# Attention stage of a macaron layer: the first three roots move from GpSimd to VectorE, and its first steps and the fetches are reordered

**Trace summary.** How to read it: one execution, slowest core, us unless ns; L and a number is a source line. 1 busy time by engine, 2 the same in 40 slices (tenths; PEclk the granted TensorE clock), 3 DMA queues, 4 the chain that set the end, 5 groups by cost and what they waited for, 6 DMA issues and landing times. The chain is left out here.

```text
span 719.7 us, 11109 instructions
## 1 busy us (share of the span) xinstructions
PE 537.8 (75%) x2977; PEld 406.7 (57%) x2977; DVE 383.2 (53%) x1191; ACT 297.3 (41%) x758; POOL 412.9 (57%) x432
## 2 busy tenths in 40 slices
PE   3989889896146889998579987767767869999800
PEld 3834678784034677777356654555333448888600
DVE  5774434443226899875833332248874426655505
ACT  4745434443034467664013442213554325555400
POOL 5213777772777877110157777635777617777750
PEclk9999999999555999999689999877688999999955
DMA  8260445553111111024412112152111423333229
GB/s 229 75 194 20 109 127 159 159 143 103 40 44 45 44 49 45 15 85 129 98 33 52 53 48 53 44 194 87 50 52 53 112 63 101 103 108 102 78 68 319
DMA packets 69221, 66.28 MB, mean 92 GB/s; under 512 B 14405, under 2 KB 56522, under 8 KB 69162
## 3 DMA queue, kind: packets, MB, share of 16 engines
q1 hardware_dynamic: 56442, 40.99, 19.8%
q0 software_dynamic: 11712, 24.12, 11.8%
q10 hardware_dynamic: 1008, 0.47, 0.3%
HBM read 36.71 MB, written 28.82 MB: 91 GB/s over the span
## 5 line engine op out<-in xcount | busy, mean ns | idle before, releaser
L2055 POOL DMA_INDIRECT ffn_pairs<-ffn_out,ffn_target x79 | 79.8, 1010 | 41.5 <-ACT ffn_out L2135 20.4
L868 POOL DMA_INDIRECT ffn_rows<-norm_rows,core_gather_id x79 | 79.9, 1012 | 39.1 <-issue 22.5
L316 POOL DMA_INDIRECT attn_back<-ffn_out_rows,core_back_slot x64 | 64.6, 1009 | 30.9 <-issue 18.4
L1772 POOL DMA_INDIRECT expert_rows<-front_norm,front_slot_int x64 | 63.7, 995 | 25.6 <-issue 18.9
L1625 ACT ACTIVATE moe_hid<-moe_hid_ps,core_b 128x320 f32<-128x320 f32 x64 | 33.1, 528 | 51.5 <-PE moe_hid_ps L1603 51.0
L1533 POOL DMA_INDIRECT moe_rows<-moe_rows,core_gather_id x40 | 38.6, 966 | 24.9 <-POOLq L642 13.0
L965 DVE TENSOR_TENSOR ffn_hid<-ffn_gate,ffn_gu_ps 128x256 f32<-128x256 f32 (+1 forms) x40 | 16.7, 418 | 67.5 <-ACT ffn_gate L946 67.3
L1543 POOL DMA_INDIRECT moe_pairs<-moe_out,core_scatter_id x40 | 39.8, 995 | 15.4 <-issue 11.3
L2158 DVE TENSOR_TENSOR ffn_hid<-ffn_gate,ffn_gu_ps 128x256 f32<-128x256 f32 (+1 forms) x40 | 16.7, 418 | 55.3 <-ACT ffn_gate L2126 55.3
L896 PE MATMUL ffn_gu_ps<-core_gate_up,ffn_rows_t 128*128 x158 | 41.7, 387 | 0.0
L2081 PE MATMUL ffn_gu_ps<-core_gate_up,ffn_rows_t 128*128 x158 | 41.0, 382 | 0.3 <-ACT ffn_rows_t L2119 0.3
(11 more groups left out here) (302 smaller groups left out, 1414.7 us busy)
## 6 DMA issues: line engine op xcount, KB each, us to landing
phase_rows<-expert_rows SPq DMA_DIRECT2D x77, 65.0 KB
ffn_out_rows<-ffn_out SPq DMA_DIRECT2D x39, 128.0 KB
core_moe_w<-in_w SPq DMA_DIRECT2D x8, 512.0 KB
moe_pairs<-core_zero SPq DMA_DIRECT2D x4, 1024.0 KB, 5.6
mixture_pair<-moe_pairs SPq DMA_DIRECT2D x8, 512.0 KB, 4.2
core_x<-in_x SPq DMA_DIRECT2D x8, 256.0 KB, 5.3
norm_rows<-front_norm SPq DMA_DIRECT2D x8, 256.0 KB, 2.0
core_gate_up<-in_gate_up SPq DMA_DIRECT2D x1, 2048.0 KB, 8.4
```

The costliest lines, as they stand in the source:

```text
L316: pool.indirect_dma_start(out=self.got[j % self.depth][:, k, b, :], out_offset=None, in_=self.rows, in_offset=bass.IndirectOffsetOnAxis(ap ...
L868: pool.indirect_dma_start(out=rows[i % ring][:, h, :], out_offset=None, in_=core.norm_rows, in_offset=bass.IndirectOffsetOnAxis(ap=core.ga ...
L1772: pool.indirect_dma_start(out=core.expert_rows, out_offset=bass.IndirectOffsetOnAxis(ap=slot_int[:, j, g:g + 1], axis=0), in_=norm[j % rin ...
L2055: pool.indirect_dma_start(out=core.ffn_pairs, out_offset=bass.IndirectOffsetOnAxis(ap=target[:, n:n + 1], axis=0), in_=out[q % deep][:, h, ...
```

**Timings so far.**

| what | before |
|---|---|
| time, median of 3 | 716.12 us (715.94 to 717.33) |
| the profiled execution's own time | 721.51 us |
| its span | 719.7 us |
| busy: PE, DVE, ACT, POOL | 537.8, 383.2, 297.3, 412.9 us |
| mean granted PE clock | 0.884 |
| L316, fetches of the attention stage | 64 x 1009 ns, 64.6 us busy |
| L328, row sums of the attention stage | 64 x 347 ns, 18.3 us busy, 27.7 us of idle time before them |

**Computes.**

```python
x = x + 0.5 * ffn(layernorm(x))                       # 2 of 16 experts a token
x = x + attn(layernorm(x))
x = x + 0.5 * ffn(layernorm(x))

def attn(x):                                          # x is normed here
    x = x + attention(rmsnorm(x, norm1_scale))
    return x + moe(rmsnorm(x, norm2_scale))           # 2 of 8 experts a token

def attention(x):                                     # 16 heads of 8, chunks of 64 tokens
    q, k = phi(rope(x @ Wq + bq)), phi(rope(x @ Wk + bk))   # phi(x) = elu(x) + 1
    S, Z = S + k^T v, Z + sum(k)                      # chunk after chunk
    return (sigmoid(x @ Wg + bg) * (q S) / (q Z)) @ Wo + bo
```

**Patch.** The roots of steps 0 to 2 are taken by DVE itself, from a bit-shifted guess and three Newton steps. In the iterations i = -1 and 0, DVE does the second half of the rotary, the rope and the feature map of step i+1, an iteration sooner than the loop did. The row sums wait for the first and the second row of a token by two semaphores. On POOL the fetches stand ahead of the second norm's power and of the root; none of the next steps' goes out before the root in steps 0 to 2, eight in steps 3 to 7. PE gets three groups of products whose results nobody reads: 80 ahead of the loop, 12 at two places in the first iterations.

```diff
+STEPS_EARLY = 2
+ROOTS_EARLY = 3
-ATTENTION_AHEAD = (3, 5, 5, 7, 8, 8, 8, 8)
+ATTENTION_AHEAD = (0, 0, 0, 8, 8, 8, 8, 8)
...
     def add(self, nc, vec, x, j):
-        vec.wait_ge(self.arrived[j % self.depth], 16 * 2 * BATCH * (j // self.depth + 1))
         for k, done in enumerate((self.half, self.used)):
+            vec.wait_ge(self.arrived[j % self.depth][k], 16 * BATCH * (j // self.depth + 1))
...
         def _(pool):
             for i in range(first, end):
+                j = i + 2
+                if within(j):
+                    back.gather_until(pool, 2 * BATCH * (j + 1) + ATTENTION_AHEAD[min(j, len(ATTENTION_AHEAD) - 1)])
                 j = i - 3
                 if within(j):
                     pool.wait_ge(sig["sums_ready"], j + 1)
                     pool.tensor_tensor(rms2[:, j, :], sum_sq[:], half[:, 0:BATCH], ALU.pow).then_inc(sig["rms2_ready"], 1)
                 j = i + 2
-                if within(j):
-                    back.gather_until(pool, 2 * BATCH * (j + 1) + ATTENTION_AHEAD[min(j, len(ATTENTION_AHEAD) - 1)])
-                    pool.wait_ge(sig["stats_ready"], j + 1)
+                if ROOTS_EARLY <= j < S:
+                    pool.wait_ge(sig["stats_ready"], j + 1 - ROOTS_EARLY)
...
+            def early_roots(j):
+                if j >= 2:
+                    vec.wait_ge(sig["ln_ready"], j - 1)
+                v = var_pair[j % 2][:]
+                link(nc.vector.tensor_single_scalar(halved[:], v.bitcast(I32), 1, ALU.arith_shift_right))
+                link(nc.vector.tensor_scalar(guess[:], halved[:], -1.0, RSQRT_GUESS, ALU.mult, ALU.add))
+                y = guess[:].bitcast(F32)
+                for n in range(3):
+                    link(nc.vector.tensor_tensor(newton[:], y, y, ALU.mult))
+                    link(nc.vector.scalar_tensor_tensor(newton[:], newton[:], -0.5, v, ALU.mult, ALU.mult))
+                    into = root_pair[j % 2][:] if n == 2 else root[:]
+                    link(nc.vector.scalar_tensor_tensor(into, newton[:], 1.5, y, ALU.add, ALU.mult))
+                    y = root[:]
+                nc.vector.tensor_tensor(offset_pair[j % 2][:], spread(neg_mean[:], 2, inner=False), root_pair[j % 2][:], ALU.mult
+                                        ).then_inc(sig["rms1_ready"], 1)
...
             for i in range(first, end):
-                if within(i):
+                if STEPS_EARLY <= i < S:
                     rotary(i, 1)
...
-                if within(i - 1):
+                if max(STEPS_EARLY, 1) <= i <= S:
                     state_after(i - 1, 1)
...
+                if STEPS_EARLY <= i < S:
+                    feature_map(i)
...
                 if within(i + 1):
                     rotary(i + 1, 0)
+                ahead = 0 <= i + 1 < STEPS_EARLY
+                if ahead:
+                    if i >= 0:
+                        state_after(i, 0)
+                    rotary(i + 1, 1)
+                    rope(i + 1)
                 if within(i + 3):
                     back.add(nc, vec, core.x[:, :, i + 3, :], i + 3)
-                if within(i):
+                if within(i) and not ahead:
                     state_after(i, 0)
                 if within(i + 3):
                     measure(i + 3)
+                    if i + 3 < ROOTS_EARLY:
+                        early_roots(i + 3)
+                if ahead:
+                    if i >= 0:
+                        state_after(i, 1)
+                    feature_map(i + 1)
...
             pe.wait_ge(sig["folded"], 1)
+            idle_products(nc, core, num_ps[:, 1, :], 80)
...
+                if i == 0:
+                    idle_products(nc, core, num_ps[:, 1, :], 12)
...
+                if i in (-1, 0):
+                    idle_products(nc, core, num_ps[:, 1, :], 12)
```

**Outcome.** The edit saved 0.9% of the run time.

The changed kernel takes 710.17 us (median of four runs, 708.23 to 712.03) against 716.04 us (four runs, 715.94 to 717.33). The ratio is 0.991, with a 95% interval of 0.9884 to 0.9936, which is 4.6 to 8.3 us. Its profiled execution took 708.23 us, its span is 706.5 us, its mean granted PE clock 0.916.

What follows compares the result with a forecast made beforehand. The prediction took GpSimd's row fetches, then VectorE at about 14 us a step, to bound the kernel. About 10 us gained at the fifth row sum, less about 1 us for TensorE waits, gave 707.0 us, range 702.5 to 712.0.

Steps and rivals of the forecast that it cites:

- row fetches and GpSimd's roots hold the fill of the attention stage: First attention steps: a fetch about every 1.25 us, each root adding 1.69 us on GpSimd; VectorE waits 27.4 us for rows.
- VectorE's work the steps behind it: Attention steps from the fifth row sum on: VectorE is the limit, at about 14 us a step.
- ScalarE's wait for offsets: Attention stage: ScalarE waits 31.1 us for GpSimd's offsets, read as showing that row fetches hold the kernel.
- The sum: First attention steps, added step by step: fourth row sum near 226 us, fifth near 235.5 instead of 245.47, about 10 us.
- 1 us for VectorE waiting on TensorE in the early steps: Early attention steps: deduction from the gain for VectorE waiting on TensorE's round trips, about 1 us.
- the strongest way to the other side: Second-norm power behind eight fetches holds ScalarE; early rotary stalls VectorE: 12 us lost against 10, 718 us; slower 0.09.
- A Newton root: First three roots on VectorE: eleven dependent small operations, 2 to 2.5 us each, mostly in idle time.
- let the early steps fill VectorE's waits: First two attention steps: rotary, rope and state done early let VectorE fill its waits for rows; no separate size.
- the sum in whole time: Whole kernel: about 10 us at the fifth row sum less about 1 us, following stages starting earlier by the same amount.

**Why the prediction was right.**

Main cause of the outcome: three pairs of inverse roots left GpSimd, the engine that issues the row fetches (before, 3.09 us passed from a fetch to the next across a root, where it is 1.25 us without one), and the fetches that feed the first steps went out without a break, forty of them ahead of GpSimd's first root. With the roots put back on GpSimd, as many fetches ahead of each as before, and all the rest of the change kept, the kernel took as long as before (ratio 0.9998, 0.9964 to 1.0033), and its attention stage 161.64 us instead of 155.03. Of these 6.6 us, 4.4 were there at the fifth row sum; the other 2.2 were lost further on, at the second norm's power, which the change puts behind eight fetches. The other way round, the kernel before with the split wait alone (a token's two rows awaited by two semaphores) had a stage of 159.95 us, and with the VectorE roots and the new fetch order added one of 155.13: 4.8 us. No run parts the roots from the fetch order, but the numbers 0, 0, 0 of the order stand for no root once the roots are gone, since GpSimd then has nothing but fetches in these steps; and the second norm's power, which the fetches also passed, first comes at 254 us, behind the fifth row sum. The second cause is the split wait, which alone took the stage from 162.08 us, the shorter of two traces of the kernel before, to 159.95. The first steps done an iteration sooner and the unread products on TensorE together are worth 0.1 us (155.13 us without both, 155.03 with both), one trace of each.

- That row fetches and GpSimd's roots hold the fill of the attention stage, and VectorE's work the steps behind it, was right. VectorE's wait for rows fell from 27.4 to 10.3 us, and the steps keep their 13.8 us in both kernels. ScalarE's wait for offsets, 31.1 us, which the prediction read as a second sign of this, went down only to 29.8 us, since 21.0 and 20.4 us of it are the wait for the very first offsets.
- The sum placed the fourth row sum near 226 us and the fifth near 235.5, on the time line of the first trace of the kernel before. Measured from the stage's start and put on that line they came at 226.0 and 236.2 us. The fifth is 9.2 us sooner; 10 were forecast. That it came this near is in part luck: the first trace's fifth sum lies 1.4 us behind that of a second trace of the same kernel, taken later, against which the gain at the fifth sum is 7.8 us.
- Of these 9.2 us, 8.5 stay by the last logits (163.50 to 155.03 us). The prediction set aside 1 us for VectorE waiting on TensorE in the early steps. VectorE did wait for projections there, 3.2 us in two waits where before it had none, but ahead of the fifth sum, so that is already in the 9.2. Most of the 0.8 us behind the fifth sum went another way. The second norm's power behind eight fetches held ScalarE for 1.6 us in two waits and the fourth feature map for 0.59 us, which is the mechanism named as the strongest way to the other side. It cost little here, and 2.83 us in one step when the roots were back on GpSimd.
- A Newton root was sized at 2 to 2.5 us; it measured 2.3 to 2.5 us with its offsets, longer than the 1.97 us that power and offsets take on GpSimd. For elementwise additions, multiplications and maxima the Trainium skill ("GPSIMD Engine Reference", section "Engine selection") names VectorE and puts GpSimd at about twice the time where there are two inputs. The one such operation that both engines do here, the offsets' multiplication (128x8), took 0.17 us on VectorE and 0.20 us on GpSimd, so not twice the time at this size. The root itself is eleven operations on VectorE against one on GpSimd, and there VectorE was the slower. The move paid all the same: behind the first root on VectorE and the half sum that follows it, VectorE still stood 3.75 us for rows.
- The share of the parts was wrong. The prediction let the early steps fill VectorE's waits and gave the split wait no term. With nothing but the early steps put back, the stage took 155.15 us, so they only reorder work that VectorE has to do anyway; the split wait was worth 2.1 us.
- The predicted 707.0 us is 3.2 us below the measured 710.2. The mis-sized term is the sum in whole time: 9 us forecast, 7.0 to 8.5 us in the stage by the two traces of the kernel before, 5.9 us (4.6 to 8.3) in the times. The 7.0 us lie within the interval of the times, the 8.5 us just outside it, and the unchanged stages alone summed to between 549.9 and 557.6 us in eight traces. Whether the change also makes a later stage a little longer stays open; none of the runs can resolve it against that spread.

**What to carry to other kernels.**

An engine that issues transfers is a path of its own: its other work is paid for by every transfer behind it, so a small operation can be worth moving to an engine on which it takes longer, as long as that engine waits for those very transfers. Await parts of a transfer apart where the work on the first part fits into the arrival of the second. Reordering the work of the engine that sets the pace gains only while that engine still has waits to fill, so look first for the point from which its steps follow one another at its own pace.

**What the runs showed of the hardware.**

A fetch by indirect DMA keeps GpSimd busy for 0.94 us, with 0.30 us to the next, in every kernel, so 1.25 us pass from one fetch to the next; single ones take up to 2.05 us. In its latency table ("DMA: Bandwidth & Descriptors", section "Latency and other measured facts") the Trainium skill gives about 1 us to the first byte of a transfer that GpSimd's software describes, and puts it down to that software's work. The 0.94 us that GpSimd is busy with a fetch are of that size; when the first byte comes, no trace here shows.

What TensorE's clock is worth depended on the order of VectorE's work. With the early steps put back, the granted clock in the first 41 us of the stage was 0.75 with the unread products and 0.54 without them, and the stage took 155.15 and 155.13 us. With the early steps, which make VectorE stand for TensorE's projections, it was 0.83 and 0.54, and the stage took 155.03 and 156.15 us. Each of these is one trace.

Stages with unchanged code summed to 549.9 to 557.6 us in eight profiled executions on more than one chip, a spread wider than the effect of this change on the whole time. Comparing one stage with itself, counted from its own start, was closer: 155.0 to 155.2 us in three kernels, though 162.1 and 163.5 us in two traces of the kernel before.
